# Expert choice two tiles behind, logits behind the probability transposes, three copies on ACT

## What was changed

DVE and POOL handle a tile's `choose`, `weigh`, `rows_of_lists` and `scatter` two steps behind, not one: DVE does them between `third_norm` of tile t - 1 and the softmax of tile t, and POOL scatters between two of the norms. PE's `ranks` go with them, behind the K projection, and the wait ahead of V is now for that tile's `slot_done`. The `logits` of tile t - 1 go from behind the K projection to behind the transposes of the probabilities, `gate_max` on DVE to behind the context softmax, and the two exponentials on ACT (`gate_exp`) to the end of its step. The transpose of `xn2` goes ahead of that of the first context chunk. The copies of context chunk 0, of K (`kT`) and of the second half of the probabilities (`pT1`) go from DVE to ACT. Two steps more are peeled off the loops, and after the last step the routing of the last two tiles is finished.

```diff
         ORDER = {
             "cross": "ctx0 ctx1 ctx2 ctx3 xn1T wq0 wq1 wq2 wq3 wk0 wk1 xpT wk2 wk3 wv0 wv1 wv2 wv3 gate0 gate1 "
                      "wo0 wo1 wo2 wo3",
-            "first": "ctx0 xn2T ctx1 ctx2 ctx3 xn1T pT0 pT1 xpT",
-            "loop": "ctx0 xn2T ctx1 xn3T ctx2 ctx3 xn1T pT0 pT1 xpT",
+            "first": "xn2T ctx0 ctx1 ctx2 ctx3 xn1T pT0 pT1 xpT",
+            "loop": "xn2T ctx0 ctx1 xn3T ctx2 ctx3 xn1T pT0 pT1 xpT",
             "last": "xn2T xn3T pT0 pT1",
             "tail": "xn3T",
         }
...
                 self.par, self.half = m % 2, i + m // 2
 
             def ahead(self, k):
-                return Tile(self.i, self.m + k)
+                other = Tile(self.i, self.m + k)
+                return None if isinstance(other.t, int) and other.t < 0 else other
 
         def tiles(eng, body):
 
             body(Tile(0, 0), "first")
-            with eng.Fori(0, T // 2 - 1) as i:
-                body(Tile(i, 1), "loop")
+            body(Tile(0, 1), "loop")
+            with eng.Fori(0, T // 2 - 2) as i:
                 body(Tile(i, 2), "loop")
+                body(Tile(i, 3), "loop")
+            body(Tile(T // 2 - 2, 2), "loop")
             body(Tile(T // 2 - 1, 1), "last")
 
         class Expert:
...
                     power("ln3", 2, x.t - 1)
                 if mode != "last":
                     power("ln1", 0, x.t + 1)
+                if x.ahead(-2) is not None:
+                    scatter(x.ahead(-2))
+                if mode != "last":
                     power("ln2", 1, x.t + 1)
-                if mode != "first":
-                    scatter(x.ahead(-1))
 
             tiles(pool, body)
             power("ln3", 2, T - 1)
+            scatter(Tile(T // 2 - 1, 0))
             scatter(Tile(T // 2 - 1, 1))
             pool.wait_ge(scattered, T * (TOPK * DMA) + DMA)
             pool.sem_inc(lists_ready, 1)
...
 
                 wait_copied(pe, t, "xn3T", mode)
                 pe.wait_ge(sig["slot_done"], y.t + CREDIT)
+                pe.wait_ge(sig["vsb_done"], t + 1 + CREDIT)
                 mm4(vl[:, 0:E], xn3T, gateT).then_inc(sig["logit_done"], 1)
 
             def ranks(y):
...
             turn_w("wo", 0, 1, 2, 3)
 
             def step(x, mode):
-                t, y, z = x.t, x.ahead(1), x.ahead(-1)
+                t, y, z, w = x.t, x.ahead(1), x.ahead(-1), x.ahead(-2)
+                fill(t, "xn2T", mode, turn(xn2), (sig["ln2_done"], t + 1 + CREDIT))
                 if mode != "last":
                     ctx_here(y)
-                    turn_ctx(t, y, mode, 0)
-                fill(t, "xn2T", mode, turn(xn2), (sig["ln2_done"], t + 1 + CREDIT))
-                if mode != "last":
-                    turn_ctx(t, y, mode, 1)
+                    turn_ctx(t, y, mode, 0, 1)
                 wait_copied(pe, t, "xn2T", mode)
                 pe.wait_ge(sig["attnT_done"], t + CREDIT)
                 project("wq", qo, "q_done")
...
                     turn_ctx(t, y, mode, 2)
                 pe.wait_ge(sig["x2_done"], t + CREDIT)
                 project("wk", ko, "k_done")
+                if w is not None:
+                    ranks(w)
                 if mode != "last":
                     turn_ctx(t, y, mode, 3)
-                if mode != "first":
-                    logits(t, z, mode)
-                if mode != "last":
                     fill(t, "xn1T", mode, turn(xn1), (sig["ln1_done"], y.t + 1 + CREDIT))
                 self_scores(x)
-                pe.wait_ge(sig["lmax_done"], t + CREDIT)
+                pe.wait_ge(sig["slot_done"], t - 1 + CREDIT)
                 values()
                 if mode != "last":
                     cross_scores(t, y, mode)
                 turn_probs(x, mode, 0)
                 turn_probs(x, mode, 1)
+                if mode != "first":
+                    logits(t, z, mode)
                 pe.wait_ge(sig["vsb_done"], t + 1 + CREDIT)
 
                 attention(x, mode, 0)
                 if mode != "last":
                     fill(t, "xpT", mode, turn(xp, M // P), (sig["xexp_done"], y.t + 1 + CREDIT))
                 attention(x, mode, 1).then_inc(sig["av_done"], 1)
-                if mode != "first":
-                    ranks(z)
                 if mode != "last":
                     readout(t, y, mode)
                 pe.wait_ge(sig["attnT_done"], t + 1 + CREDIT)
...
 
             tiles(pe, step)
             end = Tile(T // 2 - 1, 1)
+            ranks(end.ahead(-1))
             fill(T - 1, "xn3T", "tail", turn(xn3[:, end.par, :]), (sig["ln3_done"], T + CREDIT))
             logits(T - 1, end, "tail")
             ranks(end)
...
 
         @block.scalar
         def _(act):
-            for n in "xexp_done qT_done vsb_done sexp0_done sexp1_done lexp_done".split():
+            for n in "xexp_done qT_done kT_done vsb_done sexp0_done sexp1_done lexp_done".split():
                 act.sem_inc(sig[n], CREDIT)
             copy = nc.scalar.copy
 
...
                 t, y, z = x.t, x.ahead(1), x.ahead(-1)
                 cp(t, "xn2T", mode, xn2T[:, :, :], (sig["v_done"], t + CREDIT))
                 if mode != "last":
+                    cp_ctx(t, y, mode, 0)
                     cp_ctx(t, y, mode, 1)
                 act.wait_ge(sig["q_done"], t + 1 + CREDIT)
                 act.wait_ge(sig["ss1_done"], t + CREDIT)
...
                     cp(t, "xn3T", mode, xn3T[:, :, :], (sig["logit_done"], t - 1 + CREDIT))
                 if mode != "last":
                     cp_ctx(t, y, mode, 2)
+                act.wait_ge(sig["k_done"], t + 1 + CREDIT)
+                act.wait_ge(sig["ss1_done"], t + CREDIT)
+                copy(kT[:, :, :], chunks(ko[:, :], P)).then_inc(sig["kT_done"], 1)
+                if mode != "last":
                     cp_ctx(t, y, mode, 3)
-                if mode != "last":
                     cp_xn1(t, y, mode)
-                if mode != "first":
-                    gate_exp(z)
                 for a in range(2):
                     act.wait_ge(sig[f"ssub{a}_done"], t + 1 + CREDIT)
                     nc.scalar.activation(sp_sb[:, 8 * a:8 * a + 8, :], sp_sb[:, 8 * a:8 * a + 8, :], ACT.Exp,
...
                 act.wait_ge(sig["av_done"], t + CREDIT)
                 copy(v_sb[:, :], vl[:, :]).then_inc(sig["vsb_done"], 1)
                 cp(t, "pT0", mode, pT[:, 0:4, :], (sig["av_done"], t + CREDIT))
+                cp(t, "pT1", mode, pT[:, 4:8, :], (sig["av_done"], t + CREDIT))
                 if mode != "last":
                     cross_exp(y.t)
                     cp(t, "xpT", mode, xpT[:, :, :], (sig["pv_done"], y.t + CREDIT), n=M // P)
+                if mode != "first":
+                    gate_exp(z)
 
             tiles(act, body)
             cp(T - 1, "xn3T", "tail", xn3T[:, :, :], (sig["logit_done"], T - 1 + CREDIT))
...
         @block.vector
         def _(dve):
             v = nc.vector
-            for n in ("ln1_var ln1_done xmax_done xrv_done x1_done ln2_var ln2_done kT_done ssub0_done ssub1_done sp0_done sp1_done "
+            for n in ("ln1_var ln1_done xmax_done xrv_done x1_done ln2_var ln2_done ssub0_done ssub1_done sp0_done sp1_done "
                       "attnT_done x2_done ln3_var ln3_done lmax_done sel_done slot_done").split():
                 dve.sem_inc(sig[n], CREDIT)
 
...
                 dve.wait_ge(sig["slot_done"], t + 1 + CREDIT)
 
             def step(x, mode):
-                t, y, z = x.t, x.ahead(1), x.ahead(-1)
-                if mode != "last":
-                    cp_ctx(t, y, mode, 0)
+                t, y, z, w = x.t, x.ahead(1), x.ahead(-1), x.ahead(-2)
                 if mode != "first":
                     residual2(z)
                     third_norm(z)
+                if w is not None:
+                    choose(w)
                 if mode != "last":
                     first_norm(y)
-                dve.wait_ge(sig["k_done"], t + 1 + CREDIT)
-                dve.wait_ge(sig["ss1_done"], t + CREDIT)
-                v.tensor_copy(kT[:, :, :], chunks(ko[:, :], P)).then_inc(sig["kT_done"], 1)
-                if mode != "first":
-                    gate_max(z)
-
+                if w is not None:
+                    weigh(w)
+                    rows_of_lists(w)
                 for a in range(2):
                     half = slice(8 * a, 8 * a + 8)
                     dve.wait_ge(sig[f"ss{a}_done"], t + 1 + CREDIT)
...
                     link(v.reciprocal(srec[:, half], ssum[:, half]))
                     v.tensor_tensor(sp_sb[:, half, :], sp_sb[:, half, :], spread(srec[:, half], 2, S),
                                     ALU.mult).then_inc(sig[f"sp{a}_done"], 1)
-                if mode != "first":
-                    choose(z)
                 if mode != "last":
                     cross_max(y.t)
-                cp(t, "pT1", mode, pT[:, 4:8, :], (sig["av_done"], t + CREDIT))
+                    cross_sum(y.t)
                 if mode != "first":
-                    weigh(z)
```

(18 more changed lines are left out.)

## The computation

```python
x = x + xattn(layernorm(x), ctx, mask)            # 64 queries, 256 keys of width 512
x = x + attn(layernorm(x), w_q, w_k, w_v, w_o)    # 16 heads of width 32, 64 tokens
x = x + ffn(layernorm(x), gate_w, Wg, Wu, Wd, cWg, cWu, cWd)

# ffn: the routing
logits = x2d @ gate_w.T
rw = softmax(logits); scores = sigmoid(logits)
_, sel = top_k(scores, 4)
w = take_along_axis(rw, sel); w = w / w.sum()
# large: silu(x Wg) * (x Wu) * w, times Wd, for expert e
# small: the same with cWg, cWu, cWd of expert e // 2, times 0.05
```

## Where the time went without the edit

| | |
|---|---|
| time, median of 3 runs (lowest to highest) | 659.35 us (658.59 to 660.88) |
| the profiled execution's own time | 655.48 us |
| its span in the trace | 653.6 us |
| busy, share of the span | PE 87%, DVE 65%, ACT 43%, POOL 39% |
| granted TensorE clock, mean | 0.959 of full speed |
| PE busy in 270.5 to 303.5 us, between the parts | 5.98 us |
| PE busy in 303.5 to 653.6 us, the second part | 332.20 us |

### One profiled run, no edit

One profiled execution on the slowest core, in us unless ns is written; L12 is line 12 of the kernel. 1 busy time (PEld: TensorE's weight loads), 2 busy tenths in 40 slices (PEclk: granted clock), 3 DMA queues, 4 the chain that ended last, 5 costly groups with the idle time before them and its releaser, 6 DMA issues.

```text
span 653.6 us, 13994 instructions
## 1 busy us (share of the span) xinstructions
PE 571.4 (87%) x4734; PEld 489.1 (75%) x4735; DVE 422.0 (65%) x840; ACT 282.5 (43%) x464; POOL 254.3 (39%) x211
## 2 busy tenths in 40 slices
PE   4799998989898988506999999999999999999972
PEld 3486766758584847306999999999999999999961
DVE  2446666584858574485776686568777788775730
ACT  1332323122222312014666476547766667765520
POOL 5000030303031221234166665656565675565342
PEclk9899999999899989856999999999999999999988
DMA  8901221304030100166688987998889878789352
GB/s 239 265 8 41 77 60 59 111 4 115 0 115 0 48 16 17 40 171 179 183 198 241 241 219 184 222 257 188 211 208 230 246 209 218 220 193 241 78 143 27
DMA packets 94955, 93.47 MB, mean 143 GB/s; under 512 B 30589, under 2 KB 64381, under 8 KB 94928
## 3 DMA queue, kind: packets, MB, share of 16 engines
q1 hardware_dynamic: 81232, 76.26, 40.9%
q0 software_dynamic: 13696, 16.85, 13.4%
HBM read 85.66 MB, written 18.40 MB: 159 GB/s over the span
## 4 chain that ended last, share of the span: by engine, by line
PE 50%; issue 26%; DVE 8%; POOL 5%; DMA 5%; ACT 3%; SPq 1%; ACTq 0%; POOLq 0%; DVEq 0%
PE bank L943 12%; PE bank L905 11%; PE bank L917 5%; PE pair L917 5%; PE pair L905 5%; POOL list_scratch L567 3%; DMA xn<-in_L_attn_w_k_dram 2%; PE tpair L879 2%; PE tpair L679 2%; PE bank L706 2%; PE bank L737 2%; POOL rstd L516 1%; PE tpair L880 1%; DVE cgu_lo L1421 1%; ACT gu_hi L1080 1%
## 5 line engine op out<-in xcount | busy, mean ns | idle before, releaser
L604 POOL DMA_INDIRECT out_dram<-ctx_sb,back x64 | 127.7, 1995 | 113.5 <-DMA out_dram<-ctx_sb,back 52.2
L516 POOL TENSOR_TENSOR rstd<-vare,neghalf 128x1 f32<-128x1 f32 x24 | 13.5, 562 | 193.9 <-DVE vare L1177 193.5
L591 POOL DMA_INDIRECT ctx_sb<-xn_scratch,idx x64 | 71.0, 1110 | 34.0 <-issue 25.0
L905 PE MATMUL bank<-xT_hi,gu_hi 128*128 128x208 f32 x256 | 73.0, 285 | 2.5 <-DVE probs_buf L1437 2.5
L905 PE MATMUL bank<-xT_hi,gu_lo 128*128 128x208 f32 x256 | 70.8, 276 | 0.0
L905 PE MATMUL bank<-xT_lo,gu_hi 128*128 128x208 f32 x256 | 70.7, 276 | 0.0
L905 PEld LDWEIGHTS bank<-xT_hi,gu_hi 128*128 128x128 f32 x256 | 50.0, 195 | 3.3 <-DVE probs_buf L1437 2.6
L879 PE MATMUL tpair<-ident,ctx_sb 128*128 128x128 f32 x128 | 33.0, 319 | 19.5 <-DMA ctx_sb<-xn_scratch,idx 19.5
L905 PEld LDWEIGHTS bank<-xT_lo,gu_hi 128*128 128x128 f32 x256 | 49.7, 194 | 0.0
L905 PEld LDWEIGHTS bank<-xT_hi,gu_lo 128*128 128x128 f32 x256 | 49.7, 194 | 0.0
L567 POOL DMA_INDIRECT list_scratch<-entry,slot x32 | 31.8, 993 | 40.7 <-DVE slot L1308 31.0
(11 more groups left out here) (227 smaller groups left out, 1581.3 us busy)
## 6 DMA issues: line engine op xcount, KB each, us to landing
wvT<-in_L_ffn_Wd_dram SPq DMA_DIRECT2D x33, 256.0 KB, 4.7
wvT<-in_L_ffn_Wd_dram SPq DMA_DIRECT2D x66, 128.0 KB, 5.3
ctx_sb<-in_ctx_dram SPq DMA_DIRECT2D x8, 1024.0 KB, 5.2
wqT<-in_L_ffn_Wg_dram SPq DMA_DIRECT2D x17, 384.0 KB, 3.3
wqT<-in_L_ffn_Wu_dram SPq DMA_DIRECT2D x17, 384.0 KB, 4.2
wkT<-in_L_ffn_Wg_dram SPq DMA_DIRECT2D x16, 384.0 KB
wkT<-in_L_ffn_Wu_dram SPq DMA_DIRECT2D x16, 384.0 KB
woT<-in_L_ffn_cWg_dram SPq DMA_DIRECT2D x17, 256.0 KB, 4.1
```

The source lines that it names most:

```text
L516: nc.gpsimd.tensor_tensor(rstd[:, col:col + 1], vare[:, col:col + 1], neghalf[:, :], ALU.pow).then_inc(sig[f"{n}_rstd"], 1)
L591: return nc.gpsimd.indirect_dma_start(dst, None, xn_dram, bass.IndirectOffsetOnAxis(ap=at, axis=0), bounds_check=B * S - 1, oob_is_err=False)
L604: return nc.gpsimd.indirect_dma_start(of, bass.IndirectOffsetOnAxis(ap=at, axis=0), src, None, bounds_check=B * S - 1, oob_is_err=False, c ...
L905: last = nc.tensor.matmul(dst, lhsT(pw, c), xT[px][:, c, x.par, :], start=(c == 0 and n == 0), stop=(c == NC - 1 and n == 2))
```

## On the chip

The edit saved 3.7% of the run time.

The changed kernel takes 633.21 us (median of 4 runs, 630.23 to 636.49) against 658.97 us for the kernel before on the same chip (4 runs, 655.05 to 660.88): a ratio of 0.9629, 95% interval 0.9587 to 0.9671. The profiled execution of the changed kernel took 630.23 us.

A forecast was written before the change was run, and what follows sets the result against it. PE was taken to set the pace, with only its 2.9 us idle per tile winnable. 1.7 + 0.8 - 0.3 = 2.2 us in six loop tiles, 13 us, took 659.35 to 646.3 us, range 641 to 653.

The forecast's parts named there:

- the two waits: On PE in a steady tile: waits for context probabilities and third norm, said to make up most of 2.9 us idle.
- the wait for the context probabilities: PE waiting in the loop tiles for the context probabilities: 1.7 us in each of five tiles, expected to vanish.
- the third norm held up by a scatter: PE waiting for the third norm while POOL issues a scatter: about 0.8 us back per tile where PE stood.
- the strongest way to a slower kernel: Slots too late for V: a 3 us wait in six tiles, about 664 us; chance of slower 0.05.
- PE's idle time: In a steady tile: PE's work stays the same, so only its 2.9 us idle can be won.
- the new costs: Per loop tile, 0.3 us taken off; Q projection waiting for the xn2T copy perhaps 0.2, ACT copies fit idle time.
- the last tile: Last tile: the choice no longer delays the attention, worth 1 us.
- the later final norm: After the loop: the second-last tile's slots delay the final norm by about 1 us.

## Looking back

### Why the direction was right and the size was wrong

**Main cause.** A loop tile fell from 30.3 to 26.7 us on average (181.80 to 159.96 us for six). The main part is that the expert choice no longer stands on DVE between the softmax and the context maximum, so that PE no longer waits 1.7 us in each loop tile for the context probabilities. With the choice repeated there, the changed kernel took 646.33 us and not 633.21: 1.64 us a tile from the wait itself (up to 0.3 us of it may be the repeat's own length), and about 1.5 us more in the three of six tiles in which PE's clock then fell to half. Smaller parts, read from the loop tiles of the profiles, are POOL's scatter, 0.6 to 1.2 us in four of the six tiles with POOL's old order, and the logits as filler, 0.7 us a tile with the logits in their old place; the kernels took 636.38 and 635.62 us, within reach of the changed kernel's own runs (630.23 to 636.49). Put back one at a time, the choice, the logits, the scatter and the three copies cost 14.7, 4.4, 3.5 and 3.5 us in the six tiles. That is 26.1 us where 21.84 was won, so these prices cannot simply be added.

**Right: the two waits.** The forecast took 1.7 us for the wait for the context probabilities and 0.8 us for the third norm held up by a scatter, in each of six tiles. The first is borne out, 1.64 us with the choice put back. The second is about right in sum: the stretch from the Q to the K projection fell by 1.01 us in a tile where PE had waited 0.73 us, but one of the six tiles had no such wait and another only 0.25 us.

**Right: the slots are early enough for V.** The list places (slots) of the tile two steps behind have to be read out of the PSUM bank before PE writes V into it, and the strongest way to a slower kernel was a wait of 3 us for them. In the changed kernel the last slot operation ends at 123.38 us and V starts at 124.39, directly behind the scores.

**Wrong: that PE's idle time bounds the gain.** The forecast said that the work on PE stays the same, so that only the 2.9 us of PE's idle time could be won in a tile, and it added up 1.7 + 0.8 - 0.3 = 2.2 us of it. Measured were 3.64 us on average, 21.84 us in six tiles where 13.2 were forecast. In the four loop tiles in which the clock was at 1.00 in both kernels the gain was 3.03 us on average: 2.40 us of idle time, near the forecast, and 0.63 us of PE's busy time, for which the sum had no term; that is most of the 0.8 us a tile by which they beat the forecast. In one of them PE was busy for 27.20 us before and for 26.53 us after with the same 306 matmuls, and the whole new tile, 26.84 us, is shorter than the old busy time. Busy time shrinks with the waits. The Q projection and the transposes of `xn3` behind it, before and after:

```profile
121.03 3.83 PE L737 MATMUL bank<-xn2T,wqT 128*128 128x128 f32 x32
125.59 0.63 PE L679 MATMUL tpair<-ident,xn 128*128 128x128 f32 x4 [0.73 <-DVE xn L1181]
...
113.66 3.74 PE L742 MATMUL bank<-xn2T,wqT 128*128 128x128 f32 x32
117.23 0.60 PE L684 MATMUL tpair<-ident,xn 128*128 128x128 f32 x4
```

The starts lie 4.56 us apart with the wait and 3.57 without it, 0.99 us less where the row gives 0.73 us of idle time: without the wait the projection is 0.09 us shorter, and the transposes start 0.17 us before its end (ends of matmuls are modelled in the profile). The Trainium skill, Perfetto Trace Analysis, in the note ahead of its first section, calls matmul busy time a bad metric of how close a kernel is to the roofline, because matmuls are pipelined; the trace here agrees, 27.20 to 26.53 us busy for the same matmuls.

**Wrong: the logits and the new costs were mis-sized.** The forecast used the logits only to cover the context wait and took 0.3 us a tile off for new costs. The logits also fill the 0.30 us in which PE waited for ACT's copy of the probabilities; back in their old place, a tile takes 0.68 us more. The new costs did not come in sum: PE does wait there, 0.31 us for the copy of `xn2`, but from the output projection to the next Q projection the tile takes 5.38 us, 5.48 before.

**Wrong by omission: the clock.** The trace of the kernel before had it: two of its six loop tiles ran at a mean clock of 0.95 and took 31.64 and 31.03 us. The view by stretches of that trace shows the wait for the context probabilities, and what came behind it:

```profile
171.20:172.89 1.69, 0.00 (x0) 0.03 (x1) 1.62 (x6) 0.60 (x2) 0.00 (x0) 0.97 0.00 0
172.89:174.00 1.11, 1.11 (x22) 0.78 (x26) 0.88 (x6) 0.37 (x1) 0.00 (x0) 0.50 0.00 0
```

From the transpose behind the wait to the output projection these tiles took 4.39 and 4.45 us, where a tile at full clock took 2.97: 2.9 us for both. In the last tile the output projection took 5.32 us and now takes 3.70. The forecast had no term for this. It is shown to be the wait's doing: with the scatter alone moved, the kernel stayed at 657.27 us (0.9998 of before) with a clock of 0.94 in all six loop tiles; with useless transposes in the wait it took 649.46 us (0.9884), at 1.00 in these tiles. The Trainium skill, TensorE: Matmul & The Clock Gate, "What's actually happening", says that the throttled state is the default and that activity releases it; the rows agree, with 0.50 behind the wait and 1.00 where PE ran on.

**Small terms.** The forecast gave the last tile 1 us and took 1 us for the later final norm. The tile gave 2.24 us (21.71 to 19.47), since the attention's second half no longer waits 1.51 us for a copy behind the choice, nor the transpose of the third norm 0.81 us. The way from its output projection to the first expert is unchanged (38.25 and 38.26 us): DVE's operations for the second-last tile delay the final norm by 0.64 us (0.91 to 1.55 us from the variance to the norm), the last ranks are followed by the first gathered rows after 16.91 us and not 15.94, and the output projection, 1.6 us shorter, pays for both.

**Open.** What decides in which tiles the clock falls: the same wait of 1.7 us was followed by it in two of six tiles of one profile and in six of six of another. So how much of the 26 us is clock in an average execution is not settled; in the profiled ones it was 2.9 us in the loop and 1.6 us in the last tile. It is probably more on average, since the profiled execution of the kernel before had a mean clock of 0.959 over its span, and 26 others had 0.948 to 0.959: the four at 0.959 took 654.26 to 656.35 us, the eight at 0.951 or less 656.79 to 661.63 us. Nor is the copies' worth in time settled: with all three back on DVE a tile took 0.67 us more, but the time was 632.72 us, within the spread of the runs. The choice was not moved by itself in the kernel before, and the new place of the transpose of `xn2` and the peeled steps were not put back.

### What to carry to other kernels

Price a wait of PE by the stretch between two fixed PE instructions, and look at the granted clock behind it: here the idle time in the row was less than the wait cost (0.73 against 1.01 us). Where a small change removes a wait and the time stays, look at the next wait and the clock behind it before you call the change useless. In a software pipeline, work that nothing waits for soon, here a choice that is needed only for a list, belongs a step later rather than between two operations of the path.

### What was not expected of the hardware

Behind waits of 1.58 to 1.73 us on PE, in loops where it is otherwise busy, the granted clock fell to 0.50 in 2, 6 and 3 of six tiles of three kernels, and each fall cost about 1.5 us. In the loop tiles of four kernels without these waits (the longest there was 0.64 us) it stayed at 1.00. Matmuls that compute nothing of use, 1.75 us of them in each wait, made a kernel about 8 us faster (657.27 to 649.46 us).
